# Attention then a routed feed-forward layer: ScalarE rounds two turned tiles one unit earlier, in every group of the attention

## The chip, the cores and the metric

The kernel runs on one core of one Trainium2 chip. The metric is the device time of one execution in microseconds, lower is better, taken as the median of repeated runs. PE is TensorE, ACT is ScalarE, DVE is VectorE, POOL is GpSimd, SP is the SyncE queue that issues most transfers.

## The reference, cut to what matters

```python
x = x + tanh(g_xattn[0]) * xattn(layernorm(x), ctx, ctx, mask, ...)   # x: 2 x 1024 x 256
x = x + tanh(g_ffn[0]) * moe(layernorm(x), ...)                       # 8 experts, best 2, and a shared one

def xattn(q, k, v, mask, Wq, bq, Wk, bk, Wv, bv):     # 16 heads of 16, 154 keys
    scores = einsum('bhqd,bhkd->bhqk', q @ Wq.T + bq, k @ Wk.T + bk) / sqrt(d)
    return einsum('bhqk,bhkd->bhqd', softmax(where(mask, -inf, scores)), v @ Wv.T + bv)
```

All values are float32. Products that want the precision are made of three products of a rounded part ("hi") and a remainder ("lo").

## The kernel before, in words

The 2048 rows of x are 16 tiles of 128 rows, taken as 8 groups of two tiles (`GROUPS`, g = 0 to 7). The program of each engine is written out by hand; there is no scheduler. Each engine goes through its own `body(g)` for every group, and in it through 16 units (u = 0 to 15). A unit is one query tile times two heads:

- PE: `scores(g, u)`, two matmuls (L862 and L863) into one of three score banks. It waits until the exponentials of unit u - 3 have emptied that bank.
- DVE: `maxima(g, u)`, one TENSOR_REDUCE (L1320) over that bank.
- ACT: `exps(g, u)`, two exponentials (L1106) from the bank into `prob`, each with an accumulator read.

Behind these, twelve of the 16 units carry a turn: PE transposes a part of `prob` (L877, "turned"), and ACT (L1120) or DVE (L1332) copies it to `pt`. The function `late(u)` says which turn; the turns of the last step of group g - 1 lie in units 0, 1 and 2 of group g and are called turn(-3), turn(-2) and turn(-1) here; turn(0), (1), (2) lie in units 4, 5, 6, turn(3), (4), (5) in 8, 9, 10. There are two turn banks, so a turn waits until the copy of the turn before last is done: PE's turn(-1) waits for ACT's copy of turn(-3), PE's turn(5) for ACT's copy of turn(3). The products with the values (`pv`, L894) stand in units 14, 15, 7 and 8.

Other work of the group rides along in fixed units. Two tiles of it matter here.

The first norm's rows of group g + 1 (`y1`). PE turns them in unit 0 (`y_turned`, L800, four transposes of `rows`, ahead of turn(-3)), ACT rounds them to `rows_turned_hi` (`hi_of`, L1082), DVE makes the remainder `rows_turned_lo` in unit 2 (`lo_of`, L1306, behind the maxima of unit 2), and PE takes both for the query product in units 4 and 5 (`q_product`, L809), behind the scores of unit 4. Only groups 0 to 6 have it (`more`). The rounded q leaves ACT in unit 6 (`q_hi_of`, L1087).

The second norm's rows of group g - 2 (`y2`). DVE norms them in unit 3, PE turns them in unit 6, ACT rounds them to `y2t_hi`, DVE makes `y2t_lo` in unit 8, and PE takes them for the router's logits in unit 12. Groups 2 to 7 have it.

DVE has the two norms' statistics besides: in unit 9 those of group g + 2 (behind the maxima of unit 9), in unit 15 those of group g - 1. Group 6 also rounds the first feed-forward weights on ACT in units 2 to 5 (`fc_high`), with the remainders on DVE one unit later. After the last group, at about 197 us, the feed-forward layer begins; its 5 first shared blocks, then the routed blocks, fill the time to the end.

ACT's place in unit 1 and in unit 7 is set by these lines of its `body`, behind `exps(g, u)` and ahead of the unit's copy:

```python
if u == 1 and more:
    hi_of(y1t_hi[:, :, :], use_of(g, "y1"))
```

`hi_of` waits for `m_full` (PE's transposes), and its `m_hi` is what DVE's `lo_of` waits for.

Of the kernel before, what the change touches and what calls it, by code (L numbers as in the profile page):

```python
# [88 lines left out]
def build(nc, x, ctx_kv, mask, g_xattn, g_ffn, wq, bq, wk, bk, wv, bv,  # L89
          wfc_s, bfc_s, wproj_s, bproj_s, wr, wfc, bfc, wproj, bproj, out):  # L90
    ctx = ExitStack()
    with ctx:
# [300 lines left out]
        def use_of(g, what):  # L393

            if g < 2:
                return 2 * g + 2 + ("y1", "q", "out").index(what)
            if g == GROUPS - 1:
                return 5 * g - 3 + ("y2", "router", "out").index(what)
            return 5 * g - 3 + ("y1", "q", "y2", "router", "out").index(what)
# [43 lines left out]
        def late(u):  # L443

            n, i = divmod(u, NS)
            return (n - 1) * NT + i if i < NT else None
# [630 lines left out]
        def _(act):  # L1077
            A = nc.scalar.activation
            def hi_of(out, use):

                act.wait_ge(m_full, use + 1)
                A(out, misc_of(use)[:, :], ACT.Copy).then_inc(m_hi, 1)  # L1082

            def q_hi_of(use):
                act.wait_ge(m_full, use + 1)
                for hf in range(HALVES):
                    last = A(q_hi[:, hf, :], misc_of(use)[:, hf * GN:(hf + 1) * GN], ACT.Identity, bias=bq_neg[:, hf:hf + 1])  # L1087
                last.then_inc(q_his, 1)

            def k_high(b):  # L1090
                for hf in range(HALVES):
                    act.wait_ge(k_added, b * HALVES + hf + 1)
                    for a in range(NH):
                        last = A(k_hi[:, b, hf, a], k_t[:, b, hf], ACT.Copy, scale=of_pair[:, a:a + 1])
                last.then_inc(k_hi_ready, 1)

            def exps(g, u):
                par = g % 2
                n, i, hf, j = unit(u)
                h0, nh = i * NH, NH  # L1100
                if i == 0:

                    act.wait_ge(t_full, g * TURNS + n * NT + 1)
                act.wait_ge(s_max, g * UNITS + u + 1)
                for h in range(h0, h0 + nh):
                    last = A(prob[:, n, h * KV:(h + 1) * KV], s_bank[(g * UNITS + u) % S_BANKS][:, (h - h0) * KV:(h - h0 + 1) * KV], ACT.Exp,  # L1106
                             bias=negmax[:, par, j, hf, h:h + 1], scale=-1.0, accum_out=psums[:, par, j, hf, h:h + 1])
                last.then_inc(s_free, 1)

            def turned(g, v):  # L1110
                n, i, hf, j = turn_unit(v)
                if i == DVE_BANK:
                    return
                c0, m = CHUNKS[i]
                if j == 0 and i == 0:

                    act.wait_ge(pv_done, g * 2 + hf + 1)
                act.wait_ge(t_full, g * TURNS + v + 1 + TURNS - NT + 1)
                for r, a, z in rows(c0, m):
                    last = A(pt[0:r, hf, a:z, j * P:(j + 1) * P],  # L1120
                             t_bank[v % T_BANKS][0:r, (a - c0) * P:(z - c0) * P].rearrange("p (c q) -> p c q", q=P), ACT.Copy)
                last.then_inc(t_free[i], 1)

            def out_copied(g):

                act.wait_ge(pv_done, g * 2 + 2)
                A(ot[:, :, :], pv_bank[:, :], ACT.Copy).then_inc(ot_done, 1)

            def fc_high(p, slot, arrivals):
                act.wait_ge(fc_in[slot], arrivals * 16)  # L1130
                cols = slice(p * 2 * P, (p + 1) * 2 * P)
                A(fc_hi[:, :, cols], raw_fc[slot][:, :, cols], ACT.Copy).then_inc(fc_his, 1)  # L1132
# [5 lines left out]
            def body(g):  # L1138

                more = g < GROUPS - 1  # L1140
                for u in range(UNITS):
                    exps(g, u)
                    if g == 0 and u == 3:
                        k_high(1)
                    if g == GROUPS - 2 and u in FC_UNITS:
                        fc_high(u - FC_UNITS[0], 0, 1)
                    if u == 1 and more:
                        hi_of(y1t_hi[:, :, :], use_of(g, "y1"))
                    if u == 6 and more:
                        q_hi_of(use_of(g, "q"))  # L1150
                    if u == 7 and g >= 2:
                        hi_of(y2t_hi[:, :, :], use_of(g, "y2"))
                    if u == 10 and g:
                        out_copied(g)
                    if late(u) is not None and (u >= NS or g):
                        turned(g, late(u))
# [18 lines left out]
            for g in range(GROUPS):  # L1175
                body(g)
# [668 lines left out]
```

## Time and profile before

| | us |
|---|---|
| median of 3 runs | 556.19 (554.3 to 556.66) |
| the profiled execution | 555.9 |
| its span, first to last instruction | 554.1 |
| attention groups 0 to 7 | about 21 to 191 |
| PE busy / ACT busy / DVE busy over the span | 514.1 / 394.9 / 455.7 |

An instruction's duration reaches past the start of the next one on its engine; where a row gives a start and the next one's start, their difference is what it takes of the engine.

### The profile page before, as it was taken

To read this page: it belongs to the slowest core of one execution; us is meant where nothing else is said; L and a number is where in the kernel's file an instruction comes from. 1 tells how busy PE (TensorE), PEld (TensorE's weight loads), DVE (VectorE), ACT (ScalarE), POOL (GpSimd) and SP (SyncE) were. 2 spreads that over 40 slices of the span, in tenths; PEclk is the share of its full clock that TensorE was granted. 3 is DMA by queue.
4 is the path that set the end of the run, shared out by engine and by line. 5 is a ranking of instruction groups with operands and counts; after the bars stand their busy time and mean duration, and the time that the engine had idled before them with its cause. 6 is when DMAs were issued, how large, how long until landed. Compare 5 with 4: busy or idle time off the path is not lost.

```text
span 554.1 us, 13284 instructions
## 1 busy us (share of the span) xinstructions
PE 514.1 (93%) x4255; PEld 467.8 (84%) x4255; DVE 455.7 (82%) x1084; ACT 394.9 (71%) x1194; POOL 147.9 (27%) x181
## 2 busy tenths in 40 slices
PE   5779899898888899999999999999999999999995
PEld 4566576676666679999999999999999999999994
DVE  3675787787887697987898998998999899998597
ACT  2488898898898864575586787787686677765382
POOL 3200100000100012003255355354465455432200
PEclk9989999999999999999999999999999999999998
DMA  7765724326211011072587677877876777661563
GB/s 223 213 149 131 227 72 123 97 76 229 59 49 51 18 59 38 22 248 85 176 287 239 229 236 250 247 247 207 254 261 203 247 220 240 227 200 39 169 212 105
DMA packets 71166, 92.32 MB, mean 167 GB/s; under 512 B 11605, under 2 KB 58069, under 8 KB 70997
## 3 DMA queue, kind: packets, MB, share of 16 engines
q1 hardware_dynamic: 66325, 79.08, 44.9%
q0 software_dynamic: 4512, 12.33, 7.5%
q8 instruction: 21, 0.34, 0.3%
q10 hardware_dynamic: 288, 0.39, 0.2%
q14 instruction: 20, 0.16, 0.1%
HBM read 72.27 MB, written 12.24 MB: 153 GB/s over the span
## 4 chain that ended last, share of the span: by engine, by line
PE 58%; issue 26%; DVE 10%; ACT 3%; DMA 2%; ACTq 1%; POOL 0%; SPq 0%; DVEq 0%; POOLq 0%
PE scores L990 22%; PE products_pv L1005 11%; PE turned L1005 11%; PE misc L990 7%; PE turned L976 1%; DVE pj_lo L1493 1%; PE misc L809 1%; ACT h_f L1190 1%; DVE X L1787 1%; PE turned L877 1%; DVE fc_lo L1368 1%; DMA w<-in_L_xattn_Wv_dram 1%; DVE ht_hi L1509 1%; DVE ht_lo L1515 1%; DMA q_rows<-q_lo 1%
## 5 line engine op out<-in xcount | busy, mean ns | idle before, releaser
L1106 ACT ACTIVATE prob<-scores,negmax 128x154 f32<-128x154 f32 x256 | 97.6, 401 | 23.8 <-DVE negmax L1320 23.7
L990 PE MATMUL scores<-rows_turned_hi,fc_hi 128*128 128x256 f32 (+1 forms) x372 | 104.2, 280 | 1.3 <-DVE fc_lo L1368 1.3
L990 PE MATMUL scores<-rows_turned_hi,fc_lo 128*128 128x256 f32 (+1 forms) x372 | 103.7, 279 | 0.0
L990 PE MATMUL scores<-rows_turned_lo,fc_hi 128*128 128x256 f32 (+1 forms) x372 | 103.7, 279 | 0.0
L1190 ACT ACTIVATE h_f<-scores,b_now 128x256 f32<-128x256 f32 (+1 forms) x186 | 73.5, 447 | 39.8 <-PE scores L990 27.1
L1136 ACT ACTIVATE pj_hi<-raw_pj 128x512 fp32r<-128x512 f32 x100 | 60.3, 628 | 48.7 <-PE turned L1005 48.0
L1320 DVE TENSOR_REDUCE negmax<-scores 128x2 f32<-128x308 f32 x128 | 59.3, 473 | 31.9 <-PE scores L863 30.4
L1005 PE MATMUL products_pv<-pj_hi,ht_hi 128*128 128x256 f32 x248 | 72.5, 292 | 1.2 <-DVE ht_lo L1521 0.4
L990 PEld LDWEIGHTS scores<-rows_turned_hi,fc_hi 128*128 128x128 f32 x372 | 70.4, 189 | 2.7 <-issue 2.7
L1515 DVE TENSOR_TENSOR ht_lo<-h_f,ht_hi 128x512 fp32r<-128x512 f32 (+1 forms) x112 | 69.7, 623 | 3.0
L990 PEld LDWEIGHTS scores<-rows_turned_hi,fc_lo 128*128 128x128 f32 x372 | 70.6, 190 | 0.0
L990 PEld LDWEIGHTS scores<-rows_turned_lo,fc_hi 128*128 128x128 f32 x372 | 70.4, 189 | 0.0
L1005 PE MATMUL products_pv<-pj_lo,ht_hi 128*128 128x256 f32 x248 | 69.5, 280 | 0.0
L1005 PE MATMUL products_pv<-pj_hi,ht_lo 128*128 128x256 f32 x248 | 69.4, 280 | 0.0
L1493 DVE TENSOR_TENSOR pj_lo<-raw_pj,pj_hi 128x512 fp32r<-128x512 f32 x100 | 67.8, 700 | 0.0
L877 PE MATMUL turned<-ident,prob 128*128 128x128 f32 x320 | 52.8, 280 | 15.8 <-ACT pt L1120 14.1
L1368 DVE TENSOR_TENSOR fc_lo<-raw_fc,fc_hi 128x512 fp32r<-128x512 f32 x100 | 65.6, 681 | 0.5 <-ACT fc_hi L1132 0.5
L743 POOL DMA_INDIRECT rows<-x_rows,src_row x39 | 44.8, 1150 | 75.3 <-issue 45.3
L702 POOL TENSOR_TENSOR rstd<-veps,neg_half 128x2 f32<-128x2 f32 x16 | 11.5, 721 | 178.2 <-DVE veps L1294 178.2
L877 PEld LDWEIGHTS turned<-ident,prob 128*128 128x128 f32 x320 | 35.5, 140 | 26.8 <-ACT prob L1106 18.7
L1132 ACT ACTIVATE fc_hi<-raw_fc 128x512 fp32r<-128x512 f32 x100 | 55.3, 638 | 0.0
L1106 ACT ACTIVATION_READ_ACCUMULATOR prob<-scores,negmax 128x1 f32 x256 | 55.3, 216 | 0.0
(223 smaller groups left out, 1401.4 us busy)
## 6 DMA issues: line engine op xcount, KB each, us to landing
raw_pj<-in_L_ffn_Wproj_dram SPq DMA_DIRECT2D x46, 512.0 KB, 5.1
raw_fc<-in_L_ffn_Wfc_dram SPq DMA_DIRECT2D x23, 1024.0 KB, 5.0
q_rows<-q_hi SPq DMA_DIRECT2D x56, 64.0 KB, 2.0
v_blocks<-fc_lo POOLq DMA_DIRECT2D x4, 640.0 KB, 5.9
vs<-v_blocks SPq DMA_DIRECT2D x4, 640.0 KB, 4.8
X<-in_x_dram SPq DMA_DIRECT2D x8, 256.0 KB, 4.4
x_rows<-y SPq DMA_DIRECT2D x8, 256.0 KB, 2.1
raw_fc<-in_L_ffn_Wfc_s_dram SPq DMA_DIRECT2D x2, 1024.0 KB, 6.0
```

The source lines that it names most:

```text
L743: nc.gpsimd.indirect_dma_start(out=xr[:, i, :], out_offset=None, in_=x_rows, in_offset=bass.IndirectOffsetOnAxis(ap=src_row[:, q + i:q + i ...
L877: last = nc.tensor.transpose(t_bank[v % T_BANKS][0:r, (c - c0) * P:(c - c0 + 1) * P], prob[:, n, c * P:c * P + r], ident[:, :])
L990: last = mm(h_bank[p][:, c * BN:c * BN + tiles * P], w[:, k, hid], xx[:, k, 0:tiles * P], start=k == 0 and i == 0, stop=k == KC - 1 and i ...
L1005: last = mm(y_bank[i][:, 0:D], h[:, c, i * P:(i + 1) * P], w[slot][:, c, :], start=c == 0 and j == 0, stop=c == HC - 1 and j == 2)
L1106: last = A(prob[:, n, h * KV:(h + 1) * KV], s_bank[(g * UNITS + u) % S_BANKS][:, (h - h0) * KV:(h - h0 + 1) * KV], ACT.Exp, bias=negmax[:, ...
L1132: A(fc_hi[:, :, cols], raw_fc[slot][:, :, cols], ACT.Copy).then_inc(fc_his, 1)
L1136: A(pj_hi[slot][:, 2 * p:2 * p + 2, :], raw_pj[slot][:, 2 * p:2 * p + 2, :], ACT.Copy).then_inc(pj_his, 1)
L1190: last = A(h_f[:, p, c, 0:tiles * P], h_bank[p][:, c * BN:c * BN + tiles * P], ACT.Gelu_apprx_tanh, bias=b1_now[:, par, 2 * p + c:2 * p + ...
L1320: V.tensor_reduce(negmax[:, par, j, hf, h0:h0 + nh], s_bank[(g * UNITS + u) % S_BANKS][:, 0:nh * KV].rearrange("p (h k) -> p h k", k=KV), ...
L1368: V.tensor_tensor(fc_lo[:, :, cols], raw_fc[slot][:, :, cols], fc_hi[:, :, cols].bitcast(FP32), ALU.subtract)\
L1493: V.tensor_tensor(pj_lo[slot][:, chunks, :], raw_pj[slot][:, chunks, :], pj_hi[slot][:, chunks, :].bitcast(FP32), ALU.subtract)\
L1515: V.tensor_tensor(ht_lo[:, pair, rows], h_f[:, p, :, rows], ht_hi[:, pair, rows].bitcast(FP32), ALU.subtract).then_inc(h_ready, 1)
```

## The change

ACT rounds the first norm's rows at unit 0 in place of unit 1, and the second norm's at unit 6 in place of unit 7. Nothing else is edited.

```diff
-                    if u == 1 and more:
+                    if u == 0 and more:
                         hi_of(y1t_hi[:, :, :], use_of(g, "y1"))
                     if u == 6 and more:
                         q_hi_of(use_of(g, "q"))
-                    if u == 7 and g >= 2:
+                    if u == 6 and g >= 2:
                         hi_of(y2t_hi[:, :, :], use_of(g, "y2"))
```

The instructions of PE, DVE, POOL and SP stand in the same order as before. On ACT, here is group 2 from its unit 0 to its unit 2, before; `pt<-turned` is the copy of a turn, and the exponentials are `prob,psums<-scores`, with the number of the score bank:

```order
L1106 ACTIVATE prob,psums<-scores_2,negmax 128x154 x2
L1120 ACTIVATE pt<-turned_1 128x4x128
L1106 ACTIVATE prob,psums<-scores_0,negmax 128x154 x2
L1082 ACTIVATE rows_turned_hi<-misc_1 128x512
L1106 ACTIVATE prob,psums<-scores_1,negmax 128x154 x2
L1120 ACTIVATE pt<-turned_1 128x2x128
```

The same stretch of ACT in the changed kernel:

```order
L1106 ACTIVATE prob,psums<-scores_2,negmax 128x154 x2
L1082 ACTIVATE rows_turned_hi<-misc_1 128x512
L1120 ACTIVATE pt<-turned_1 128x4x128
L1106 ACTIVATE prob,psums<-scores_0,negmax 128x154 x2
L1106 ACTIVATE prob,psums<-scores_1,negmax 128x154 x2
L1120 ACTIVATE pt<-turned_1 128x2x128
```

The rounding has moved past one copy and one pair of exponentials, which both come one rounding later now; the exponentials of unit 2 stand where they stood.

ACT in units 6 to 8 of the same group, before:

```order
L1087 ACTIVATE q_hi<-misc_0,bq_neg 128x256 x2
L1120 ACTIVATE pt<-turned_0 128x2x128
L1120 ACTIVATE pt<-turned_0 80x128
L1106 ACTIVATE prob,psums<-scores_0,negmax 128x154 x2
L1082 ACTIVATE y2t_hi<-misc_1 128x512
L1106 ACTIVATE prob,psums<-scores_1,negmax 128x154 x2
```

And in the changed kernel:

```order
L1087 ACTIVATE q_hi<-misc_0,bq_neg 128x256 x2
L1082 ACTIVATE y2t_hi<-misc_1 128x512
L1120 ACTIVATE pt<-turned_0 128x2x128
L1120 ACTIVATE pt<-turned_0 80x128
L1106 ACTIVATE prob,psums<-scores_0,negmax 128x154 x2
L1106 ACTIVATE prob,psums<-scores_1,negmax 128x154 x2
```

Here it has moved past the two copies of turn(2) and the exponentials of unit 7.

## Rows read from the trace of the kernel before

**Rows 1.** Stretch (groups 1, 4, 6): us, busy PE, PEld, DVE, ACT, POOL, PE clock

```profile
45.65:66.32 20.67, 17.91 (x148) 12.73 (x146) 15.29 (x45) 17.75 (x81) 2.31 (x4) 1.00 0.57 165
...
108.61:129.75 21.14, 18.94 (x159) 14.05 (x157) 16.64 (x49) 18.22 (x82) 1.38 (x3) 1.00 0.45 126
...
150.89:173.00 22.11, 18.57 (x157) 14.03 (x156) 17.45 (x44) 20.23 (x85) 0.69 (x2) 1.00 0.18 49
```

**Rows 2.** Waits in group 3: us in total, times, longest

```profile
ACT prob L1106 <- DVE negmax L1320: 2.9, 5, 0.8
...
DVE rows_turned_lo L1306 <- ACT rows_turned_hi L1082: 1.0, 1, 1.0
```

**Rows 3.** Timeline of group 4, units 0 to 5: start, duration, engine, line, idle before

```profile
107.78 0.60 PE L800 MATMUL misc<-ident,rows 128*128 128x128 f32 x4
...
108.61 0.39 ACT L1106 ACTIVATE prob<-scores,negmax 128x154 f32<-128x154 f32 x1 [0.75 <-DVE negmax L1320]
...
109.14 1.10 DVE L1320 TENSOR_REDUCE negmax<-scores 128x2 f32<-128x308 f32 x2 [0.63 <-PE scores L863]
...
109.36 0.59 ACT L1120 ACTIVATE pt<-turned 128x512 f32<-128x512 f32 x1
...
110.09 0.52 PE L877 MATMUL turned<-ident,prob 128*128 128x128 f32 x3 [0.37 <-ACT pt L1120]
...
110.56 0.62 ACT L1082 ACTIVATE rows_turned_hi<-misc 128x512 fp32r<-128x512 f32 x1
...
110.74 0.41 PE L862 MATMUL scores<-k_rows,q_rows 96*128 96x308 f32 x1
...
111.04 0.42 ACT L1106 ACTIVATE prob<-scores,negmax 128x154 f32<-128x154 f32 x1
...
111.21 0.69 DVE L1306 TENSOR_TENSOR rows_turned_lo<-misc,rows_turned_hi 128x512 fp32r<-128x512 f32 x1 [0.97 <-ACT rows_turned_hi L1082]
...
111.96 0.39 PE L809 MATMUL misc<-rows_turned_hi,wq_hi 128*128 128x256 f32 x1 [0.66 <-DVE rows_turned_lo L1306]
...
112.78 0.60 PE L877 MATMUL turned<-ident,prob 128*128 128x128 f32 x4
...
113.14 0.39 PE L862 MATMUL scores<-k_rows,q_rows 96*128 96x308 f32 x1
...
114.21 0.49 PE L877 MATMUL turned<-ident,prob 128*128 128x128 f32 x3
```

**Rows 4.** Timeline of group 4, units 6 to 10

```profile
115.03 0.48 DVE L1320 TENSOR_REDUCE negmax<-scores 128x2 f32<-128x308 f32 x1 [0.85 <-PE scores L863]
...
118.42 0.64 ACT L1082 ACTIVATE y2t_hi<-misc 128x512 fp32r<-128x512 f32 x1
...
119.09 0.69 DVE L1306 TENSOR_TENSOR y2t_lo<-misc,y2t_hi 128x512 fp32r<-128x512 f32 x1 [0.36 <-ACT y2t_hi L1082]
...
119.21 0.30 PE L863 MATMUL scores<-mask_big,ident_r 128*128 128x308 f32 x1
...
119.70 0.47 DVE L1320 TENSOR_REDUCE negmax<-scores 128x2 f32<-128x308 f32 x1
...
120.42 0.52 PE L877 MATMUL turned<-ident,prob 128*128 128x128 f32 x3 [0.28 <-ACT pt L1120]
...
121.74 0.39 ACT L1106 ACTIVATE prob<-scores,negmax 128x154 f32<-128x154 f32 x1 [0.69 <-DVE negmax L1320]
```

**Rows 5.** Timeline of group 0: exponentials of unit 1, the remainder in unit 2

```profile
25.54 0.39 ACT L1106 ACTIVATE prob<-scores,negmax 128x154 f32<-128x154 f32 x1 [2.15 <-DVE negmax L1320]
...
26.91 0.69 DVE L1306 TENSOR_TENSOR rows_turned_lo<-misc,rows_turned_hi 128x512 fp32r<-128x512 f32 x1 [0.31 <-ACT rows_turned_hi L1082]
```

**Rows 6.** Timeline of group 6, PE's turn(5)

```profile
164.48 0.52 PE L877 MATMUL turned<-ident,prob 128*128 128x128 f32 x3 [0.95 <-ACT pt L1120]
```

**Rows 7.** Timeline of group 7, the maxima of units 9 and 10

```profile
182.61 1.10 DVE L1320 TENSOR_REDUCE negmax<-scores 128x2 f32<-128x308 f32 x2 [0.51 <-PE scores L863]
```

**Rows 8.** Stretch after the attention, columns as in the first group

```profile
210.00:540.00 330.00, 328.31 (x2817) 326.74 (x2817) 290.60 (x619) 228.53 (x504) 127.31 (x132) 0.99 0.61 200
```

## The prediction

> **What bounds the kernel now.** I read four views in this order. First the busy times by stretch, each stretch from the first exponential of one group to that of the next [rows 1]. In the inner groups, 2 to 5, a group takes 21.14 us, with ACT busy for 18.22 (86%), PE for 18.94 and DVE for 16.64. No engine is full: the attention runs on a chain that passes between engines. Then the waits of one group [rows 2]: ACT waits 2.9 us, all of it for DVE's maxima, and DVE waits 1.0 us once for ACT's rounded rows, the thing that the change moves. Then the timeline, to see which of these waits lie on the chain.
>
> In units 0 to 5 [rows 3] the chain is easy to follow backwards. PE's first query product starts at 111.96, after PE stood idle for 0.66 us; it waited for DVE's remainder, which started at 111.21 after 0.97 us of idle DVE; that waited for ACT's rounding at 110.56. ACT was not late by itself: the rounding stood behind the copy of turn(-3) and the exponentials of unit 1. PE had the transposes ready at 107.78 + 0.60 = 108.38, and ACT finished the exponentials of unit 0 at 109.36. From 111.96 on PE runs without a wait up to the scores of unit 9, which end at 119.21 + 0.30 = 119.51, and DVE's maxima of unit 6 wait 0.85 us for PE [rows 4]. So PE's late start of the query product is passed on to the middle of the group. There DVE's maxima of unit 9 (119.70) could have started at about 119.54, but stood behind the second norm's remainder (119.09), which had waited 0.36 us for ACT. Behind these maxima come the statistics of unit 9, and then the maxima of unit 10, for which ACT waits 0.69 us until 121.74 [rows 4].
>
> **The change, part by part.** Nothing is added or removed; all durations stay. ACT's rounding takes 111.04 - 110.56 = 0.48 us of the engine [rows 3]. I follow group 4.
>
> The first norm, DVE's side. ACT can round at 109.36, ends at 109.98, and DVE is free after its maxima of unit 2, at 109.14 + 1.10 = 110.24, or about 110.2 since starts overlap a little. So the remainder starts at 110.2 in place of 111.21: 1.0 us earlier.
>
> The first norm, what is pushed back. The copy of turn(-3) and the exponentials of unit 1 come 0.48 us later; those of unit 2 (111.04) do not move. PE's turn(-1) starts 0.14 after that copy ends (109.36 + 0.59 = 109.95, then 110.09), so at 110.57. The scores of unit 3 follow it, 0.48 later. The scores of unit 4 started at 110.74, just after the exponentials of unit 1, the last thing on ACT before the rounding at 110.56, had freed the bank, so they move to 111.22. This is the price. The remainder is done at 110.9 and PE need not wait for it any more: scores and six products without a wait take 114.21 - 113.14 = 1.07 us (units 5's). PE's turn(0) starts at 111.22 + 1.07 = 112.3, in place of 112.78: the gain of PE is 0.47 us, out of the 1.0 that DVE gained.
>
> Then on ACT. The maxima of units 3 and 4 come 0.9 us earlier (they stood behind the remainder), so ACT loses its waits there, and at unit 6 it is held by the maxima, now at 115.03 - 0.47 = 114.56. All scores up to unit 9 come 0.47 earlier; those of unit 9 end at 119.04.
>
> The second norm. Its rounding (118.42) moves ahead of two copies and a pair of exponentials, to about 116.5, and PE's transposes for it are there by then (they follow the scores of unit 6, for which DVE waited until 115.03). The remainder then follows the maxima of unit 8 without a wait and is done before 119.04. The maxima of unit 9 start at 119.08 and not 119.70: 0.62 us, which are the 0.47 of PE and the 0.16 for which the remainder stood in the way. With the first move alone the rounding would start near 117.7 and its remainder would end near 118.95, still before 119.04. So I expect the second move to add nothing beside the first; alone it would be worth 0.16 us in a group.
>
> The rest of the group hangs on those maxima: the statistics, the maxima of unit 10, ACT's exponentials at 121.74. PE's turn(5) (120.42, waiting 0.28 us for ACT's copy) comes 0.8 earlier, enough. So the inner groups shorten by 0.62 us each.
>
> The others. Group 1 [rows 1] has no second norm; PE's path gives its 0.47, and I take 0.5. Group 0: ACT waits 2.15 us before the exponentials of unit 1, so the rounding hides there for nothing, and DVE waited 0.31 us for it [rows 5]; I take 0.3. Group 6: ACT is busy for 20.23 of 22.11 us [rows 1] with the feed-forward weights, and PE's turn(5) waits 0.95 us for ACT's copy [rows 6]. The exponentials of units 2 and 3 have no slack there; what ACT gains is the wait ahead of unit 4, and I take 0.45, between zero and 0.62. Group 7 has no first norm, and its DVE waits 0.51 us for PE's scores after the remainder [rows 7]: 0.
>
> Sum: 0.3 + 0.5 + 4 x 0.62 + 0.45 = 3.7 us. The feed-forward layer behind it keeps PE busy for 328.3 of 330 us [rows 8], so it starts earlier by what the attention gains and takes as long as before. From the profiled execution's 555.9 this makes 552.2; the median of the runs shown is 0.3 above that execution, so 552.5, or 0.67% less.
>
> **Bounds.** Low: if turn(0) gains only what PE's idle row says (0.66 less the 0.48 pushed back, 0.18) and the maxima of unit 9 gain 0.16 besides, a group gains 0.34, and six groups 2.0 us. High: if each of the six groups got all of DVE's 0.97 us, 5.8. The middle is nearer, since the timed 1.07 us of unit 5 is the same work as unit 4's.
>
> **The rivals.**
> - Small gain: the low bound, 554.2. For it speaks that PE's scores of units 3 and 4 really are on the path; against it, the 1.07 us.
> - No change, 556.2: ACT is the limit, and what it does first does not matter. ACT has 86% of the time, and its sum of work is as before. Against it stand the 2.9 us of waits in a group, which leave room for 0.62. The Trainium skill, Perfetto Trace Analysis, section Identifying the Most-Contended Engine, says in this sense to take the engine with the highest occupancy and work on that one first; for TensorE it takes the weight loads' busy time and not the matmuls'. By that rule ACT (86%, against 66% for the weight loads, 14.05 of 21.14) is the engine, and a change that leaves its work alone would be worth nothing; the trace agrees on the share but shows ACT waiting five times in a group.
> - Slower, 559.1: turn(-1) and the scores of units 3 and 4 start 0.48 us later in each of six groups, 2.9 us together, and the query product was waiting for PE all along. This decides once PE's idle time ahead of the product is below 0.48. The rows give 0.66 for the matmul.
> - Also slower would be ACT waiting in unit 0 for transposes that are not done. They have 109.36 - 108.38 = 0.98 us to spare, so I give this next to nothing.
>
> **How the numbers follow.** Forecast case (552.5, from 551.2 to 553.4): 0.6. A gain larger than that: 0.05. Small gain: 0.2. No change: 0.1. Slower: 0.05. Half a per cent, 2.8 us, is about what a measurement of this kernel tells from no change. The forecast case lies beyond it except for its weak end, the small gain lies within. Faster by over 0.5% has 0.63, within 0.32, slower 0.05. The range from 551.0 to 555.0 takes in the small gain and leaves out no change and slower, and some of the large gain.
>
> **What would show it.** In groups 1 to 6: DVE's idle time before `rows_turned_lo` gone (0.97 us in group 4); PE's turn(-1) and the scores of unit 4 0.48 us later after the group's first exponential (2.13 before, 2.6 after); turn(0) at 3.7 in place of 4.17; the maxima of unit 9 at 10.5 in place of 11.09; the stretch of an inner group 20.5 in place of 21.14; group 7 as before. I am wrong if the scores of unit 4 wait for something else, if turn(0) doesn't come earlier, or if the inner groups shorten and something after unit 9 takes it back.

## The result, and the profile after

The changed kernel has a median of 550.96 us (549.88 to 551.52, 4 runs) against 555.84 (554.3 to 556.66, 4 runs) for the kernel before: a ratio of 0.9908, 95% interval 0.9887 to 0.9929. A later repeat gave 552.2 us (6 runs) against 556.29 (11 runs), ratio 0.9924, 0.9902 to 0.9947. So the change gains 0.8 to 0.9%, where 0.67% was forecast. In microseconds that is 4.9 in the first comparison and 4.1 in the repeat, against 3.7. The first median lies 0.04 us below the range given, which ended at 551.0.

Where the time came from is seen in the length of the groups, from the first exponential of one to that of the next. Group 7 has no next group, so its end is counted with the rest.

| | start of group 0 | group 0 | 1 | 2 | 3 | 4 | 5 | 6 | start of group 7 to the end |
|---|---|---|---|---|---|---|---|---|---|
| before | 22.53 | 23.12 | 20.67 | 21.15 | 21.14 | 21.14 | 21.14 | 22.11 | 381.1 |
| changed | 22.54 | 22.56 | 20.09 | 20.43 | 20.41 | 20.45 | 20.43 | 21.58 | 379.6 |
| gain | | 0.56 | 0.58 | 0.72 | 0.73 | 0.69 | 0.71 | 0.53 | 1.5 |
| forecast | | 0.3 | 0.5 | 0.62 | 0.62 | 0.62 | 0.62 | 0.45 | 0 |
| changed, repeat | 23.66 | 21.99 | 20.07 | 20.42 | 20.40 | 20.41 | 20.41 | 21.57 | 382.0 |

Groups 1 to 6 gain 3.96 us together, where the forecast had 0.5 + 4 x 0.62 + 0.45 = 3.43. They come out again in the repeat to 0.04 us a group. Group 0's length and the 1.5 us at the end don't repeat; they are taken up below.

Groups 4 and 6 as in [rows 1], of the changed kernel (us, busy PE, PEld, DVE, ACT, POOL, PE clock):

```profile
106.03:126.48 20.45, 18.57 (x159) 14.05 (x157) 16.63 (x49) 18.21 (x81) 1.39 (x3) 1.00 0.46 130
...
146.91:168.49 21.58, 18.32 (x157) 14.07 (x156) 17.45 (x44) 20.02 (x85) 0.69 (x2) 1.00 0.19 50
```

ACT and DVE do in group 4 what they did: 18.21 us and 16.63, after 18.22 and 16.64. Only the idle time around the work has shrunk. The waits of group 3, for comparison with [rows 2]:

```profile
ACT prob L1106 <- DVE negmax L1320: 2.2, 3, 0.8
...
PE turned L877 <- ACT pt L1120: 1.6, 2, 0.9
```

ACT waits 0.7 us less for the maxima, the length that the group has lost. DVE's wait for `rows_turned_hi`, 1.0 us before, has no row any more. PE's wait for the copy of turn(-3) has grown to 0.9, from the 0.37 of [rows 3]: it stands where the price was expected, and the copy-first experiment below tests whether it is the price. The timeline of group 4, units 0 to 5, beside [rows 3]:

```profile
106.03 0.39 ACT L1106 ACTIVATE prob<-scores,negmax 128x154 f32<-128x154 f32 x1 [0.75 <-DVE negmax L1320]
...
106.57 1.10 DVE L1320 TENSOR_REDUCE negmax<-scores 128x2 f32<-128x308 f32 x2 [0.63 <-PE scores L863]
...
106.78 0.59 ACT L1082 ACTIVATE rows_turned_hi<-misc 128x512 fp32r<-128x512 f32 x1
...
107.26 0.60 ACT L1120 ACTIVATE pt<-turned 128x512 f32<-128x512 f32 x1
...
107.58 0.68 DVE L1306 TENSOR_TENSOR rows_turned_lo<-misc,rows_turned_hi 128x512 fp32r<-128x512 f32 x1
...
108.00 0.52 PE L877 MATMUL turned<-ident,prob 128*128 128x128 f32 x3 [0.86 <-ACT pt L1120]
...
108.10 0.41 ACT L1106 ACTIVATE prob<-scores,negmax 128x154 f32<-128x154 f32 x1
...
108.46 0.42 ACT L1106 ACTIVATE prob<-scores,negmax 128x154 f32<-128x154 f32 x1
...
108.66 0.41 PE L862 MATMUL scores<-k_rows,q_rows 96*128 96x308 f32 x1
...
109.05 0.28 PE L809 MATMUL misc<-rows_turned_hi,wq_hi 128*128 128x256 f32 x1
...
109.76 0.60 PE L877 MATMUL turned<-ident,prob 128*128 128x128 f32 x4
```

Taken from the group's first exponential (108.61 before, 106.03 after), the rounding starts at 0.75 in place of 1.95, the copy of turn(-3) at 1.23 in place of 0.75, and DVE's remainder at 1.55, right behind the maxima, in place of 2.60. PE now idles 0.86 us before turn(-1), up from 0.37; the scores of unit 4 start at 2.63, after 2.13. The 0.66 us ahead of the query product are gone: it starts 0.39 behind the scores of unit 4, and no idle time stands ahead of it. Turn(0) starts at 3.73 in place of 4.17.

The same group, from turn(0)'s copy to unit 10, beside [rows 4]:

```profile
111.19 0.59 ACT L1120 ACTIVATE pt<-turned 128x512 f32<-128x512 f32 x1
...
111.80 0.60 PE L800 MATMUL misc<-ident,y 128*128 128x128 f32 x4
...
112.24 0.49 PE L877 MATMUL turned<-ident,prob 128*128 128x128 f32 x3
...
113.98 0.61 ACT L1082 ACTIVATE y2t_hi<-misc 128x512 fp32r<-128x512 f32 x1
...
115.46 0.68 DVE L1306 TENSOR_TENSOR y2t_lo<-misc,y2t_hi 128x512 fp32r<-128x512 f32 x1
...
116.06 0.31 PE L863 MATMUL scores<-mask_big,ident_r 128*128 128x308 f32 x1
...
116.41 0.48 DVE L1320 TENSOR_REDUCE negmax<-scores 128x2 f32<-128x308 f32 x1 [0.27 <-PE scores L863]
...
118.46 0.39 ACT L1106 ACTIVATE prob<-scores,negmax 128x154 f32<-128x154 f32 x1 [0.69 <-DVE negmax L1320]
```

The second matmul of unit 9's scores starts at 10.03 in place of 10.60, which is 0.57 us earlier and not 0.47. DVE now waits for it, so the maxima of unit 9 start at 10.38 in place of 11.09: a gain of 0.71 where 0.62 was forecast. The exponentials of unit 10 keep that, 12.43 in place of 13.13, and so does the group.

### The profile page after: what moved, and what is told of

Read it like the earlier page. It is cut to its first block, busy times and chain, and to the rows that moved or that the text cites. A ratio compares the mean times of both kernels' runs of the same rounds, so it can differ in the third digit from the quotient of the medians.

```text
span 548.1 us, 13284 instructions
## 1 busy us (share of the span) xinstructions
PE 508.7 (93%) x4255; PEld 464.8 (85%) x4255; DVE 455.5 (83%) x1084; ACT 394.4 (72%) x1194; POOL 147.2 (27%) x181
## 4 chain that ended last, share of the span: by engine, by line
PE 55%; issue 26%; DVE 11%; ACT 3%; DMA 2%; SPq 1%; POOL 1%; DVEq 0%; POOLq 0%; ACTq 0%
PE scores L990 21%; PE products_pv L1005 11%; PE turned L1005 10%; PE misc L990 7%; PE turned L976 1%; ACT h_f L1190 1%; DVE pj_lo L1493 1%; PE turned L877 1%; DVE X L1787 1%; DMA X<-in_x_dram 1%; SPq L416 1%; PE scores L862 1%; DVE ht_hi L1509 1%; DVE fc_lo L1368 1%; PE misc L809 1%
```

## The experiments

Group lengths come from one profile each. They tell the theories apart better than the times do: those of groups 2 to 5 of one kernel lie within 0.12 us, mostly within 0.05, while the times of one kernel's runs spread over 1 to 4 us.

**The first move alone.** Against the changed kernel:

```diff
-                    if u == 6 and g >= 2:
+                    if u == 7 and g >= 2:
                         hi_of(y2t_hi[:, :, :], use_of(g, "y2"))
```

> Only the first move: the first norm's rows at unit 0, the second norm's left at unit 7. Theory (the first move carries the whole gain, the second only removes a cover that the first has removed already): the inner groups take 20.43 us as in the changed kernel, the run is at 551.0, and the remainder of the second norm ends just before the scores of unit 9. Rival (each move has a share of its own, 0.16 us a group for the second): inner groups at 20.59, the run at 551.8.

551.0 us (4 runs), ratio to before 0.9907 (0.9885 to 0.9929); groups 2 to 5 at 20.42 to 20.46. Group 4, units 8 and 9; its first exponential is at 107.43:

```profile
117.17 0.69 DVE L1306 TENSOR_TENSOR y2t_lo<-misc,y2t_hi 128x512 fp32r<-128x512 f32 x1 [0.24 <-ACT y2t_hi L1082]
...
117.45 0.31 PE L863 MATMUL scores<-mask_big,ident_r 128*128 128x308 f32 x1
...
117.80 0.48 DVE L1320 TENSOR_REDUCE negmax<-scores 128x2 f32<-128x308 f32 x1
```

The second remainder still waits 0.24 us for ACT, but the maxima of unit 9 start at 10.37, as in the changed kernel. The second move adds nothing beside the first: the forecast's step holds.

**The second move alone.**

```diff
-                    if u == 0 and more:
+                    if u == 1 and more:
                         hi_of(y1t_hi[:, :, :], use_of(g, "y1"))
```

> Only the second move: the second norm's rows at unit 6, the first norm's left at unit 1. Theory: the maxima of unit 9 come 0.16 us earlier and nothing else, inner groups at 20.98, the run 0.8 us below the kernel before. Rival: the 0.36 us for which VectorE waited there all come back, inner groups at 20.78, 1.8 us. If neither, and the inner groups stay at 21.14, then the remainder was not on the path at all.

554.55 us (10 runs), ratio 0.9977 (0.9958 to 0.9997); groups 2 to 5 at 21.00 to 21.02, so 0.13 us each, where 0.16 was forecast. The maxima of unit 9, group 4 (first exponential at 107.16):

```profile
117.18 0.68 DVE L1306 TENSOR_TENSOR y2t_lo<-misc,y2t_hi 128x512 fp32r<-128x512 f32 x1
...
118.10 0.48 DVE L1320 TENSOR_REDUCE negmax<-scores 128x2 f32<-128x308 f32 x1 [0.24 <-PE scores L863]
```

The remainder is out of the way, and DVE waits for PE's scores, which are late because of the query product. They start at 10.94, 0.15 before those of [rows 4].

**The 0.1 us that the forecast missed.** Part of the gain arises behind turn(0). These are rows of the trace of before, ACT's copy in its unit 4 and PE's unit 6:

```profile
114.62 0.59 ACT L1120 ACTIVATE pt<-turned 128x512 f32<-128x512 f32 x1
...
114.83 0.60 PE L800 MATMUL misc<-ident,y 128*128 128x128 f32 x4
...
115.36 0.52 PE L877 MATMUL turned<-ident,prob 128*128 128x128 f32 x3
```

Turn(2) needs the bank that ACT's copy of turn(0) frees at 114.62 + 0.59 = 115.21, and starts 0.15 later. No idle time is printed for it. Yet it starts 0.53 behind `y_turned`, where it takes 0.44 in the changed kernel (111.80, 112.24), and its transposes last 0.52, as all do here that waited, and not 0.49. If it waited for the copy, an earlier copy alone must give 0.1 us. In this experiment both roundings stay where they were before, and ACT copies turn(0) ahead of the exponentials of unit 4 and not behind them; against the kernel before:

```diff
+                    if u == 4 and g:
+                        turned(g, late(u))
                     exps(g, u)
...
-                    if late(u) is not None and (u >= NS or g):
+                    if late(u) is not None and (u >= NS or g) and not (u == 4 and g):
                         turned(g, late(u))
```

> The kernel before, with ACT's copy of turn(0) ahead of the exponentials of unit 4 in place of behind them, in groups 1 to 7; both roundings where they were. Theory (the 0.1 us a group that my sum missed is a wait of PE's turn(2) for this copy): turn(2) comes 0.1 us earlier after the group's first exponential (6.65 in place of 6.75) and an inner group takes 21.04. Rival (the 0.1 has another cause): turn(2) at 6.75 and 21.14.

One run, groups 2 to 5 at 20.85 to 20.97. In group 4 the first exponential is at 108.12:

```profile
113.05 0.60 ACT L1120 ACTIVATE pt<-turned 128x512 f32<-128x512 f32 x1
...
114.33 0.60 PE L800 MATMUL misc<-ident,y 128*128 128x128 f32 x4
...
114.77 0.49 PE L877 MATMUL turned<-ident,prob 128*128 128x128 f32 x3
```

With the copy out of the way, turn(2) is 0.44 behind `y_turned` and lasts 0.49, at 6.65 in place of 6.75: the wait is shown, and its 0.1 us. The group gained more than the 0.1 that was expected of it. Its maxima of unit 9 are at 10.82, 0.27 earlier: 0.13 from PE, and 0.14 because ACT's rounding of the second norm, and with it the second remainder, also came earlier. Group 6, in which ACT rounds weights, lengthened to 23.66, by 1.55 us. That is not the copy's doing, as far as the trace shows: ACT's copy of the products in unit 10 starts at 14.90 there and at 14.83 in the kernel before, so up to this point only 0.07 us are lost, and right behind it lies a piece at the lower clock, which group 6 of the kernel before doesn't have (its clock is 1.00 in [rows 1]):

```profile
166.00:168.00 2.00, 2.00 (x11) 1.97 (x10) 0.58 (x2) 1.99 (x10) 0.00 (x0) 0.50 0.29 69
```

So the 556.4 us of this single run say nothing against the 0.1 us; the whole kernel was not timed again.

**The price: copy first, then rounding.** Against the changed kernel; ACT's order in unit 0 is now the exponentials, the copy of turn(-3), the rounding:

```diff
                     exps(g, u)
+                    if u == 0 and g:
+                        turned(g, late(u))
...
-                    if late(u) is not None and (u >= NS or g):
+                    if late(u) is not None and (u >= NS or g) and u:
```

> The changed kernel with the order of unit 0 on ACT turned about: exponentials, copy of turn(-3), rounding (in the changed kernel the rounding stands ahead of the copy). Theory (what holds PE back in units 3 and 4 is the score bank that the exponentials of unit 1 free, not turn(-1)): turn(-1) and the scores of unit 3 come 0.48 us earlier, the scores of unit 4 and all behind them as in the changed kernel, inner groups at 20.43, the run at 551.0. Rival (turn(-1), which waits for the copy, holds the rest): the scores of unit 4 come 0.48 earlier too, inner groups near 20.0, the run near 548.5.

550.73 us (5 runs), ratio 0.9909 (0.988 to 0.9938); groups 2 to 5 at 20.41 to 20.45. Group 4's PE (first exponential at 105.57):

```profile
107.05 0.52 PE L877 MATMUL turned<-ident,prob 128*128 128x128 f32 x3 [0.37 <-ACT pt L1120]
...
108.18 0.41 PE L862 MATMUL scores<-k_rows,q_rows 96*128 96x308 f32 x1 [0.33 <-ACT prob L1106]
...
109.28 0.60 PE L877 MATMUL turned<-ident,prob 128*128 128x128 f32 x4
```

Turn(-1) is back at 1.48, and it is worth nothing: the scores of unit 4 now wait 0.33 us for their bank and start at 2.61, since the exponentials of unit 1 are as late as in the changed kernel. Turn(0) is at 3.71. So the bank of unit 4 alone is enough for the whole price; turn(-1) only stands in the same time.

**The reverse: the copy behind both.** ACT's order is exponentials of unit 0, rounding, exponentials of unit 1, and then the copy of turn(-3).

```diff
                     exps(g, u)
+                    if u == 1 and g:
+                        turned(g, late(0))
```

(and unit 0's own copy left out, as above).

> The changed kernel with ACT's copy of turn(-3) last: exponentials of unit 0, rounding, exponentials of unit 1, copy. Theory (PE's turn(-1) waits for this copy, and the scores of units 3 and 4 stand behind it): turn(-1) at 2.69 us after the group's first exponential (1.97 in the changed kernel), turn(0) at 4.4, inner groups at 21.1, so the whole gain is gone. Rival (the copy has slack): inner groups at 20.43.

One run, 556.43 us; groups 2 to 5 at 21.03 to 21.09, where the kernel before has 21.14. In group 4:

```profile
110.27 0.52 PE L877 MATMUL turned<-ident,prob 128*128 128x128 f32 x3 [1.60 <-ACT pt L1120]
...
110.91 0.30 PE L862 MATMUL scores<-k_rows,q_rows 96*128 96x308 f32 x1
111.06 0.31 PE L863 MATMUL scores<-mask_big,ident_r 128*128 128x308 f32 x1
...
111.90 0.60 PE L877 MATMUL turned<-ident,prob 128*128 128x128 f32 x4
```

The first exponential of this group is at 107.56. Turn(-1) waits 1.60 us, to 2.71, and turn(0) is at 4.34, behind even the 4.17 of before. The rounding comes as early as in the changed kernel, and the gain is gone. What the early rounding is worth depends on what it pushes back, as the forecast's slower rival had it; in the change itself the push is small enough. The two rows at 110.91 and 111.06, the scores of unit 4, are taken up below.

**Is ACT the limit?** Two kernels give ACT a needless copy of 128x512 elements into a tile that nobody reads, in groups 1 to 7, once behind the exponentials of unit 9 and once behind those of unit 12. The outputs are computed as before.

```diff
+        scratch = att_sb("scratch", [P, 4, P])
...
                     exps(g, u)
+                    if u == 9 and g:
+                        A(scratch[:, :, :], ident[:, :].unsqueeze(1).to_broadcast([P, 4, P]), ACT.Copy)
```

> The changed kernel with a needless copy on ACT (128x512, to a tile of its own) behind the exponentials of unit 9, in groups 1 to 7, where ACT waits 0.69 us for the statistics. Theory (the chain passes between engines; ACT has waits to give): inner groups stay at 20.43 us, groups 6 and 7, where that wait is small or missing, grow by up to 0.5. Rival (ACT, the engine with the largest share, bounds the group, and each piece of work on it counts): inner groups at 20.9 to 21.0.

> The same needless copy on ACT behind the exponentials of unit 12, where ACT runs without a wait and PE's turn(8) waits for its next copy. Theory: every group grows by the 0.5 us of the copy, inner groups at 20.9 to 21.0, some 3.5 us in all. If the place did not matter it would cost what the one in unit 9 costs.

In unit 9 (one run, 553.32 us): groups 2 to 5 at 20.39 to 20.46, unchanged, and only group 6, with the weights' rounding, 0.5 us longer. In unit 12 (one run, 559.48): groups 2 to 5 at 20.92 to 20.98, 0.5 us longer each, group 6 at 22.11. ACT's busy time over the span rose by 3.2 us and by 3.7, for 7 copies. The same half microsecond of work costs nothing in one place and its whole length in another. The share of busy time can't tell these places apart.

Group 1 of the kernel with the copy in unit 12 took 22.04 us, 1.95 more than in the changed one. That is more than the copy, which costs 0.5 elsewhere. In this group lies this stretch of 2 us:

```profile
64.00:66.00 2.00, 2.00 (x18) 0.88 (x14) 0.10 (x1) 0.27 (x2) 0.00 (x0) 0.50 0.48 126
```

The granted clock is 0.50, the 1.2 GHz level, while PE is busy for all of the 2.00 us.

**Query product one unit earlier.** If after the change PE's turn(0) is bound by the scores of unit 4 and the six products behind them, PE can do half of the products in unit 3, in the time in which it would wait.

```diff
-                    if u in (4, 5) and more:
-                        q_product(use_of(g, "q"), (u - 4,))
+                    if u in (3, 5) and more:
+                        q_product(use_of(g, "q"), (u // 4,))
```

> The changed kernel with PE's first half of the query product in unit 3, behind that unit's scores, in place of unit 4. Theory: turn(-1) still waits for ACT's copy, so the scores of unit 3 start at 2.25 us after the group's first exponential, the product at 2.63 and the scores of unit 4 at 3.34; turn(0) stays at 3.7, inner groups at 20.43. Rival (it is enough to have the product ahead of the wait for the bank): turn(0) at 3.4, inner groups at 20.15.

One run, 550.29 us, and timed again:

> The kernel with the first half of the query product in unit 3 (and the rounding ahead of the copy), timed. The look at it gave inner groups of 20.34 in place of 20.43: 0.09 us in each of six groups, so 0.5 us below the changed kernel, 550.4.

551.51 us (6 runs), ratio 0.9903 (0.988 to 0.9926); groups 2 to 5 at 20.29 to 20.35 in both profiles, 0.1 us below the changed kernel: neither the theory (20.43) nor the rival (20.15). Group 4 of the first run (first exponential at 105.77):

```profile
108.39 0.28 PE L809 MATMUL misc<-rows_turned_hi,wq_hi 128*128 128x256 f32 x1
...
109.09 0.30 PE L862 MATMUL scores<-k_rows,q_rows 96*128 96x308 f32 x1
...
109.38 0.60 PE L877 MATMUL turned<-ident,prob 128*128 128x128 f32 x4
```

The first product now starts at 2.62, ahead of the scores of unit 4 at 3.32, and turn(0) at 3.61 in place of 3.73. From turn(-1) to turn(0) PE does the same matmuls in both kernels, in another order, and no idle time is printed in either. Yet in the changed kernel there is a wait: the exponentials of unit 1 end at 108.10 + 0.41 = 108.51 there and free the bank, and the scores of unit 4 start 0.15 later, at 108.66, the same lag behind a release as turn(2)'s. Their first matmul lasts 0.41, as in the copy-first kernel, where its wait is printed, and the second starts 0.24 behind it (2.63, 2.87). Here the first lasts 0.30 and the second follows by 0.14 (3.32, 3.46), since the bank has long been free. That it isn't the products ahead that do this is shown by the kernel with the copy behind both: there the same two matmuls stand behind other scores, with a bank that has long been free, and the first lasts 0.30 and the second follows by 0.15 (110.91, 111.06). So the 0.1 us are the end of a second wait too short to be printed.

**Both: product earlier, and copy first.** In the kernel with the earlier product, turn(-1) holds the product back. So an earlier turn(-1), by the order with the copy first, should now be worth its time, I thought.

> Both orders at once: on ACT the copy of turn(-3) ahead of the rounding in unit 0, on PE the first half of the query product behind the scores of unit 3. Theory: now the scores of unit 3 start at 1.76, the product at 2.35, as soon as the remainder is done, and the scores of unit 4 at 3.1 find their bank free; turn(0) at 3.45 in place of 3.73, inner groups at 20.17, the run at 549.5. Rival (the 0.48 us that was pushed back has its price somewhere else): inner groups at 20.43, the run at 551.

551.2 us (6 runs), ratio 0.9922 (0.991 to 0.9934); groups 2 to 5 at 20.39 to 20.42, and not at 20.17. My theory fell. Group 4 (first exponential at 107.41):

```profile
108.89 0.52 PE L877 MATMUL turned<-ident,prob 128*128 128x128 f32 x3 [0.37 <-ACT pt L1120]
...
109.26 0.69 DVE L1308 TENSOR_TENSOR rows_turned_lo<-misc,rows_turned_hi 128x512 fp32r<-128x512 f32 x1 [0.23 <-ACT rows_turned_hi L1082]
...
110.01 0.39 PE L809 MATMUL misc<-rows_turned_hi,wq_hi 128*128 128x256 f32 x1 [0.32 <-DVE rows_turned_lo L1308]
...
111.12 0.60 PE L877 MATMUL turned<-ident,prob 128*128 128x128 f32 x4
```

With the copy ahead, the rounding is later by the copy; DVE's remainder waits for it and starts at 1.85 in place of 1.55, and the product, which then waits 0.32 us for the remainder, starts at 2.60: the moment at which turn(-1) had let it start in the kernel without this edit, 2.62. I had moved one wait away and not asked who else stood behind the rounding. The two orders exchange one wait for another of the same end.

**The changed kernel again**, for the 1.5 us of the stretch after the attention, which the first pair of profiles had shown and the forecast had at nothing.

> The changed kernel once more, on the same chip as the others of this call. Theory: 4.5 us below the kernel before, from the attention alone; the stretch behind it takes as long in both, and what one profiled execution showed there (1.5 us less, without the drop of TensorE's clock at 247 us) does not return as a difference of the two. Rival: the change also shortens that stretch, 6 us in all.

Its numbers stand in the section above. The stretch takes 382.0 us here, 0.9 more than before and not 1.5 less. So the 1.5 us are no fixed part of the change. Most of them is a drop of PE's clock that the profiles of before and of this run have and the first profile of the changed kernel hasn't (below). Whether the change makes the drop rarer stays open. In the 14 profiles it goes together with the granted clock of the whole run: 0.990 or less in the ten with the drop, 0.992 or more in the four without. Among the timed runs whose clock is on record, 6 of 10 of the changed kernel have 0.992 or more, and 2 of 36 of the kernel before. If each such run is 1.5 us shorter, that is about 0.8 us of the measured gain, an estimate from these counts.

**What comes next: the statistics of unit 9.** After the change the chain in the middle of a group goes through DVE: the maxima of unit 9, the statistics of group g + 2 behind them, and only then the maxima of unit 10, for which ACT waits 0.69 us. This kernel has the earlier product, and moves the statistics behind the maxima of unit 10, and the first norm of that group from unit 11 to 12:

```diff
-                    if u == 9 and g < GROUPS - 2:
+                    if u == 10 and g < GROUPS - 2:
...
-                    if u == 11 and g < GROUPS - 2:
+                    if u == 12 and g < GROUPS - 2:
```

> The same, and VectorE's statistics of the next first norm behind the maxima of unit 10 in place of unit 9, that norm itself in unit 12 in place of 11. Theory (the chain runs from the maxima of unit 9 through these statistics to the maxima of unit 10, for which ACT waits 0.69 us): that wait goes, the exponentials of unit 10 start 0.8 us earlier, groups 0 to 5 are 0.6 to 0.8 us shorter, the run near 546.5. Rival (another wait takes its place at once, as the maxima of unit 11 then stand behind the statistics): no change.

549.97 us (4 runs), ratio to before 0.9885 (0.9866 to 0.9905), the fastest of the study. Groups 2 to 5 take 19.77 to 19.85, group 1 19.56. Group 4, first exponential at 104.16:

```profile
114.44 0.48 DVE L1320 TENSOR_REDUCE negmax<-scores 128x2 f32<-128x308 f32 x1 [0.28 <-PE scores L863]
...
115.05 0.48 DVE L1320 TENSOR_REDUCE negmax<-scores 128x2 f32<-128x308 f32 x1
...
115.69 0.39 ACT L1106 ACTIVATE prob<-scores,negmax 128x154 f32<-128x154 f32 x1
```

ACT's wait of 0.69 us before the exponentials of unit 10 is gone; they start at 11.53, not at 12.43 as in the changed kernel or 12.32 as with the earlier product. Of these 0.79 us 0.55 are left at the exponentials of unit 11 (13.41 for 13.96) and in the group, since the maxima of unit 11 now stand behind the statistics: the rival is right in part. Yet the median is 3.5 us above what was expected, and 546.5 would be 3.8 below the single run of 550.29 of the kernel with the earlier product, whose timed median is 551.51. Measured beside the changed kernel in the same comparison, the medians differ by 552.2 - 549.97 = 2.2 us, and groups 1 to 6 by 123.28 - 120.34 = 2.9 us in one profile of each. What is missing is within what the stretch behind the attention varies by (below): it takes 382.0 us in this profile, which has the clock drop, and 380.8 in the timed kernel with the earlier product, which hasn't. So the shorter groups are shown, and the time that they bring only roughly.

## Why the prediction was right or wrong

**What bounds the kernel.** Right. The attention is bound by a chain that passes between engines, and shortening it shortened each group with every engine's work as before. The rival "ACT is the limit" is out by the two needless copies: one of them added ACT's time and cost nothing in groups 2 to 5. The Trainium skill (Perfetto Trace Analysis, section Identifying the Most-Contended Engine) says to take the engine with the highest occupancy first. That a change which only reorders that engine would be worth nothing was the prediction's own inference from it, and the inference falls here: a pure reorder took 0.7 us off a group. ACT's share rose from 86% to 89% (18.21 of 20.45), as a result of the gain and not as its limit.

**The price, 0.48 us.** Right in size and place: scores of unit 4 at 2.63 where 2.6 was given. The copy-first kernel shows that their bank alone holds them there, with turn(-1) 0.49 earlier.

**PE's gain at turn(0), 0.47.** Right: 3.73 where 3.7 was given, a gain of 0.44. The 1.07 us without a wait, taken from unit 5, were 109.76 - 108.66 = 1.10 in unit 4.

**The scores of unit 9: the step that failed.** The prediction said that "from 111.96 on PE runs without a wait up to the scores of unit 9", and passed on 0.47 us. PE did wait once in between, about 0.1 us, at turn(2), for ACT's copy of turn(0). After the change the copy ends at 111.19 + 0.59 = 111.78, 0.46 ahead of turn(2), so the scores of unit 9 gained 0.57. The term of the inner groups, sized at 0.62 us, measures 0.69 to 0.73. In group 1 turn(2) stands right at the copy's release in both kernels, 0.14 behind its end, so it gains what ACT's copy gains, 0.57 us (5.82 for 6.39), and the group 0.58 for 0.5. Group 6's 0.53 for 0.45 is another path, the one that the forecast named, ACT's waits up to unit 4: its exponentials start at 5.36 in place of 5.87, and turn(2) waits a whole 1.0 us for ACT in both kernels. That the wait of the inner groups existed, and that its removal alone brings turn(2) forward by 0.1, is shown by the kernel that copies turn(0) ahead.

Groups 1 to 6 gave 3.96 - 3.43 = 0.53 us more than forecast, and 0.45 of it lie in groups 1 to 5, by this step. Without them the first median would have been near 551.4, inside the range. The first comparison gave 4.9 - 3.7 = 1.2 us more than forecast; the other 0.7 lie outside groups 1 to 6, and the runs don't tie them to the change. That the repeat's 552.2 lies inside the range and near the forecast doesn't make the step right: groups 1 to 6 gained 4.07 us there.

**The second move.** Right: nothing beside the first, 0.13 us a group alone (0.16 given).

**Group 0.** 0.3 was given and 0.56 measured. DVE's wait of [rows 5] did go; the same row after the change has no idle time:

```profile
26.63 0.68 DVE L1306 TENSOR_TENSOR rows_turned_lo<-misc,rows_turned_hi 128x512 fp32r<-128x512 f32 x1
```

By that point 0.29 us had been gained. The other 0.27 came later in the group, and can't be put down to the change: PE works at the lower clock in this part of group 0, and when it is given the higher one differs. The second from 31 to 32 us, of before and then of the changed kernel (the clock is the number behind POOL's):

```profile
31.00:32.00 1.00, 1.00 (x7) 1.00 (x7) 0.19 (x1) 1.00 (x5) 0.00 (x0) 0.55 0.03 8
```

```profile
31.00:32.00 1.00, 1.00 (x10) 0.99 (x9) 0.00 (x0) 0.80 (x5) 0.00 (x0) 0.98 0.73 221
```

Over all profiles of this study group 0 took 21.5 to 23.1 us, and it started at 21.9 to 24.4.

**Group 7.** Right, 0: its maxima wait for PE's scores as in [rows 7], by more now, since the remainder ahead of them is earlier:

```profile
178.10 1.09 DVE L1320 TENSOR_REDUCE negmax<-scores 128x2 f32<-128x308 f32 x2 [0.79 <-PE scores L863]
```

They start 9.61 us after the group's first exponential, as before (182.61 - 173.00).

**The stretch behind the attention.** Given at no change. In the profiled pair it was 1.5 us shorter, which the repeat took back. Before, it held a piece in which PE was busy all the time and its clock went down to half:

```profile
246.00:248.00 2.00, 2.00 (x15) 2.00 (x15) 0.95 (x2) 0.60 (x1) 0.00 (x0) 0.73 1.10 354
248.00:250.00 2.00, 2.00 (x12) 2.00 (x11) 1.79 (x10) 0.00 (x0) 0.00 (x0) 0.50 1.09 391
```

and in the first profile of the changed kernel it didn't. There the same part of the stretch runs at the full clock:

```profile
243.50:245.50 2.00, 2.00 (x20) 2.00 (x19) 1.57 (x10) 0.00 (x0) 0.00 (x0) 1.00 1.08 399
```

In 246 to 250 us 27 matmuls started (15 + 12), where 40 would start in two stretches like that last one: 13 of 40 are missing, about 1.3 of the 4 us, most of the 1.5. The shorter groups give 4.0 us in groups 1 to 6 and 0.3 in group 0, together 4.3: the repeat measured 4.1, the first comparison 4.9. Whether the change has a further share through the drop is open, as said above, and so is this term of the forecast.

**What it would have taken.** The copy of turn(0) was in the trace of before, ending 0.15 us ahead of turn(2). Had each of PE's turns been set against the end of the copy that frees its bank, groups 1 to 5 would have had 0.1 more each and the forecast 552.5 - 0.5 = 552.0.

## What to carry to other kernels

- "Without a wait" is a claim about every dependency of every instruction in the stretch. A wait of 0.1 us prints no idle time; it shows in the start that follows a release by the same 0.14 or 0.15 us as waits that are printed, in a pitch longer than that of the same pair elsewhere (0.53 for 0.44), and in the longer duration of the instruction that waited (0.52 for 0.49 for a turn, 0.41 for 0.30 for the scores of unit 4).
- Moving work to an earlier place on an engine gains what the waiting side gets, less what is pushed back, and both ends have to be followed to the same instruction. Here it was 1.05 for DVE and 0.44 for PE; with the copy also pushed behind, the same early rounding gained next to nothing.
- When a wait is removed, ask who else stands behind the same release before the second one is counted.

## What the runs showed of the hardware

PE's granted clock fell to the 1.2 GHz level (0.50) for some 3 to 7 us in stretches in which PE was busy all or nearly all the time. Behind the attention this came at much the same place of the work, between 238 and 254 us, in ten of the 14 profiles, and in four it didn't come: the first of the changed kernel, the one of the first move alone, and both of the kernel with the earlier product. Three profiles have such a piece inside the attention besides: group 0 of the copy-first kernel, group 1 of the one with the copy in unit 12 and group 6 of the one that copies turn(0) ahead. One drop cost 1.3 us by the count of matmuls above, and 1.45 in group 1 (22.04 less 20.09 and the copy's 0.5). What makes it fall there, the runs don't show.

The time from the start of group 7 to the end was 379.3 to 380.8 us in the four profiles without the drop and 380.3 to 383.7 in the ten with it (the last with a needless copy in group 7): a spread as large as the whole gain.

The two matmuls of a unit's scores started 0.14 to 0.15 us apart where their bank had long been free, behind products and behind other scores alike, and 0.24 where the first stood at the release of its bank. The printed waits of PE for ACT shown here end 0.14 or 0.15 us behind the end of ACT's instruction, and the two short waits without printed idle time have the same lag.
